# An attention and mixture-of-experts layer on one core: stage boundaries, buffers and bank assignment reworked in seven places

## The edit

In projection: four q buffers instead of two; the second batch's x goes to a place of its own and is loaded between the two halves of Wq; the transposes of the first batch use four banks instead of two, the low part of Wq's first half is made chunk by chunk, and the first product waits for each chunk; biases are loaded and negated two heads per batch; PE runs 28 transposes of the identity while the first layernorm runs. Between projection and attention: the query and key operands of attention lie over the transposed x of projection, and those of the first batch and head pair are loaded, and the constants set, during the projection of the last batch; attention waits for the remaining stores after it has begun. Between attention and output: the output block doesn't wait for the last store of oT before it begins; Wo is split in four parts instead of two, interleaved with the first rows; PE runs 14 transposes of the identity first. In output: the third shared weight is split at tile 3 instead of tile 30, and the last two tiles' x1 is made by two DVE operations instead of one of DVE and two of POOL. Shared expert: a bank for each of the four down products (three in routing), whose last chunk comes after the others of all tiles.

```diff
+            xT_queries = attention.enter_context(nc.sbuf_tensor("xT_queries", [P, 4 * S], F32R))
+            xT_keys = attention.enter_context(nc.sbuf_tensor("xT_keys", [P, 4 * (AHEAD + S)], F32R))
+            xT_queries_odd = attention.enter_context(nc.sbuf_tensor("xT_queries_odd", [P, 4 * S], F32R))
...
# stage_project
-        xT_hi = [sb(f"xT_hi{i}", [P, DC, S], F32R) for i in range(2)]
-        xT_lo = [sb(f"xT_lo{i}", [P, DC, S], F32R) for i in range(2)]
-        q_hi, q_lo = sb("q_hi", [P, 2, S], F32R), sb("q_lo", [P, 2, S], F32R)
+        xT_hi = [a[:].rearrange("p (c n) -> p c n", c=DC) for a in (xT_queries, xT_queries_odd)]
+        xT_lo = [xT_keys[:, 0:DC * S].rearrange("p (c n) -> p c n", c=DC), sb("xT_lo_odd", [P, DC, S], F32R)[:]]
...
+        xin.append(resident[:, at_end:at_end + TB * D].rearrange("p (t d) -> p t d", t=TB))
+        first_x_bank = x_bank + [bank(psum, 6), bank(psum, 7)]
...
             for j in range(2):
                 sp.dma_start(wq_stage[j], Wq[:, j * INNER // 2:(j + 1) * INNER // 2].rearrange("(c p) n -> p c n", p=P)
                              ).then_inc(wq_loaded[j], 16)
+                if j == 0:
+                    load_x(1, 2)
             sp.dma_start(wkv_stage, Wkv.rearrange("(c p) n -> p c n", p=P)).then_inc(wkv_loaded, 16)
-            sp.wait_ge(xT_full, DC)
-            load_x(1, 0)
-            sp.wait_ge(weights_lo, 2)
+            sp.wait_ge(weights_lo, DC + 1)
             load_x(2, 1)
...
-            for b in range(B - 3, B):
+            for b in range(B - 3, B - 1):
                 rows(b)
-            for k in range(2):
-                sp.wait_ge(q_stored[k], 16 * IC * B)
-            sp.wait_ge(k_stored, 16 * 2 * B)
+            for k in range(4):
+                sp.wait_ge(q_stored[k], 16 * IC // 2)
+            sp.wait_ge(k_stored, 16 * 2)
             sp.wait_ge(mask_stored, 16)
+            sp.wait_ge(proj_full, NP * (B - 1))
+            load_queries(sp, dram, operands, queries_loaded, 0, 0)
+            load_keys(sp, dram, operands, keys_loaded, 0)
+            sp.wait_ge(keys_cleared, 3)
+            load_mask(sp, dram, operands, keys_loaded, 0)
+            rows(B - 1)
...
             normalise(0)
-            lower_wq(0)
+            for c in range(DC - 1):
+                lower_wq(0, slice(c, c + 1))
+            split_low(0, 0, range(0, 2))
+            lower_wq(0, slice(DC - 1, DC))
+            split_low(0, 0, range(2, DC))
...
             step(B - 2, 0)
+            set_constants()
             step(B - 1, 1, split=False)
...
                     for c in range(DC):
+                        if first and n == 0:
+                            pe.wait_ge(xT_lo_ready, c + 1)
+                            pe.wait_ge(weights_lo, c + 1)
                         pe.matmul(out, hi[:, c, :], xT_hi[k][:, c, :], start=(c == 0), stop=False)
...
+            pe.wait_ge(ln_stats, 1)
+            for _ in range(28):
+                pe.transpose(proj_bank[0][:, 0:P], ident[:], ident[:])
             transpose_x(0, 0, range(DC))
...
# stage_attend
-            load_null(sp, null_key, 0, null_loaded)
-            load_queries(0, 0)
-            load_queries(0, 1)
+            load_queries(sp, dram, operands, queries_loaded, 0, 1)
+            for k in range(4):
+                sp.wait_ge(q_stored[k], 16 * IC * B // 2)
+            sp.wait_ge(k_stored, 16 * 2 * B)
...
             for k in range(2):
-                sp.wait_ge(o_stored[k], 16 * B * NH // 2)
                 sp.wait_ge(w_stored[k], 16 * B * WC)
...
# stage_output
-        WO_PARTS = [(0, 4), (4, IC)]
+        WO_PARTS = [(lo, lo + 2) for lo in range(0, IC, 2)]
-        SPLIT_AT = {0: 0, 1: 1, T - 2: 2}
+        SPLIT_AT = {0: 0, 1: 1, 3: 2}
+        ALONE = T - 2
...
+                if known(t) and t >= ALONE:
+                    if t == ALONE:
+                        dve.wait_ge(x1_steps, 2 * t)
+                    dve.scalar_tensor_tensor(out=x1[k][:], in0=out_bank[k], scalar=moments[:, k, 0:1], in1=g_rows[:],
+                                             op0=ALU.subtract, op1=ALU.mult).then_inc(x1_steps, 1)
+                    dve.wait_ge(x1_steps, 2 * t + 1)
+                    dve.wait_ge(x_loaded[k], 16 * m + 16)
+                    dve.scalar_tensor_tensor(out=x1[k][:], in0=x1[k][:], scalar=rstd[:, k:k + 1], in1=x_in[k][:],
+                                             op0=ALU.mult, op1=ALU.add).then_inc(x1_steps, 1)
+                    return
...
+            for _ in range(14):
+                pe.transpose(out_bank[0][:, 0:P], ident[:], ident[:])
             steps(pe, step)
...
# stage_shared
-        up_bank, y_bank = [bank(psum, k) for k in (4, 5)], [bank(psum, k) for k in (6, 7)]
+        up_bank, y_bank = [bank(psum, k) for k in (4, 5)], [bank(psum, k) for k in (0, 1, 6, 7)]
...
                 pe.wait_ge(h_lo_ready, SC * u + SC - 1)
-                for t in range(2):
-                    if u:
-                        pe.wait_ge(total_ready, TB * u + t - 1)
+                if u:
+                    pe.wait_ge(total_ready, TB * u)
+                for t in range(TB):
                     down(t, range(0, SC - 1))
                 pe.wait_ge(h_lo_ready, SC * u + SC)
-                for t in range(2):
+                for t in range(TB):
                     down(t, range(SC - 1, SC)).then_inc(y_full, 1)
-                for t in range(2, TB):
-                    pe.wait_ge(total_ready, TB * u + t - 1)
-                    down(t, range(0, SC)).then_inc(y_full, 1)
```

More of the change, by code:

```diff
@@ L105, in build @@
         wo_loaded = ctx.enter_context(nc.semaphore("wo_loaded"))
+        o_stored = [ctx.enter_context(nc.semaphore(f"o_stored{i}")) for i in range(2)]
         with ExitStack() as attention:
@@ L137, in build, with load_queries, load_keys, load_mask @@
         stage_shared(nc, dram, psum, ident, spare, shared, route, x1, x1_loaded, x1T, partial, out, ys_stored)
+def load_queries(eng, dram, operands, queries_loaded, b, hp):
+    queries, queries1 = operands[0][hp % 2], operands[1][hp % 2]
+    for dst, name in ((queries[0:DH], "q_hi"), (queries[DH:P], "q_lo"), (queries1[0:DH], "q_hi")):
+        eng.dma_start(dst.bitcast(F32), dram[name][bass.ds(b, 1), hp * P:(hp + 1) * P, :].rearrange(
+            "a (h d) s -> d (a h) s", d=DH)).then_inc(queries_loaded[hp % 2], 16)
+def load_keys(eng, dram, operands, keys_loaded, b):
+    keys, keys1 = operands[2], operands[3]
+    for dst, name in ((keys[0:DH], "k_hi"), (keys[DH:P], "k_hi"), (keys1[0:DH], "k_lo")):
+        eng.dma_start(dst[:, bass.ds(b % 2, 1), AHEAD:AHEAD + S].rearrange("p a s -> p (a s)").bitcast(F32),
+                      dram[name][bass.ds(b, 1)].rearrange("a p s -> p (a s)")).then_inc(keys_loaded, 16)
+def load_mask(eng, dram, operands, keys_loaded, b):
+    eng.dma_start(operands[3][DH:DH + 1, bass.ds(b % 2, 1), AHEAD:AHEAD + S].rearrange("p a s -> p (a s)").bitcast(F32),
+                  dram["mask"][:, bass.ds(b * S, S)]).then_inc(keys_loaded, 16)
+def load_null(eng, cond, dst, row, loaded):
+    for part in (slice(0, DH), slice(DH, P)):
+        eng.dma_start(dst[part, :], cond[row:row + 1, :].rearrange("a d -> d a"),
+                      allow_slow_non_contiguous=True).then_inc(loaded, 16)
 def load_x1(eng, dram, x1, b, k, x1_loaded):
@@ L216, in stage_project @@
         wq_stage = [wo_x1[:, 0:at].rearrange("p (c n) -> p c n", c=DC), wq_rest[:]]
+        q_hi, q_lo = [[first[:, i, :] for i in range(2)] + [wo_x1[:, (2 * i + half) * S:(2 * i + half + 1) * S].bitcast(F32R)
+                                                            for i in range(2)] for half, first in enumerate(q_first)]
         wkv_stage = wo_x1[:, at:at + DC * 2 * DH].rearrange("p (c n) -> p c n", c=DC)
@@ L228, in stage_project @@
         loaded = sem("small_inputs_loaded")
-        wq_loaded, wkv_loaded = [sem(f"wq_loaded{j}") for j in range(2)], sem("wkv_loaded")
+        wq_loaded, wkv_loaded = [sem(f"wq_loaded{j}") for j in range(2)], sem("wkv_and_second_x_loaded")
         bias_loaded = [sem(f"bias_loaded{i}") for i in range(TB)]
@@ L232, in stage_project @@
         weights_hi, weights_lo = sem("weights_hi"), sem("weights_lo")
-        x_loaded = [sem(f"x_loaded{i}") for i in range(2)]
-        ln_stats, ln_moments, ln_shifted, ln_rstd = sem("ln_stats"), sem("ln_moments"), sem("ln_shifted"), sem("ln_rstd")
+        x_loaded = [sem(f"x_loaded{i}") for i in range(2)] + [wkv_loaded]
+        ln_stats, ln_moments, rstd_steps = sem("ln_stats"), sem("ln_moments"), sem("rstd_steps")
         xn_ready = sem("xn_ready")
@@ L237, in stage_project @@
         proj_full, q_hi_ready, q_lo_ready = sem("proj_full"), sem("q_hi_ready"), sem("q_lo_ready")
-        q_stored = [sem(f"q_stored{k}") for k in range(2)]
-        k_lo_ready, k_stored, mask_stored = sem("k_lo_ready"), sem("k_stored"), sem("mask_stored")
+        k_lo_ready, mask_stored = sem("k_lo_ready"), sem("mask_stored")
+        null_split = sem("null_split")
```

(58 more changed lines are left out.)

187 lines of the change are left out of this document (92 added, 95 removed).

## What the kernel has to compute

```python
xn = layernorm(x, g_in)
q = (xn @ Wq) heads (16 x 64), scaled by 64 ** -0.5
k, v = split(xn @ Wkv)                     # one key/value head, plus a null key and value
attn = softmax(q @ k.T + bias, causal and masked)
x1 = x + layernorm((attn @ v) @ Wo, g_out)

scores = softmax((x1 @ wt.T + cond @ wg.T) / 2)          # 8 experts, the best 2, renormalised
y = sum of weight * ((leaky(x1 @ w_gate) * (x1 @ w_up)) @ w_down)   over the 2 experts
p = (leaky(x1 @ sw_gate) * (x1 @ sw_up)) @ sw_down       # shared expert
out = x1 + y + p
```

## Baseline

| | us |
|---|---|
| median of 3 runs | 1679.45 (1674.40 to 1686.86) |
| the profiled execution: time | 1681.98 |
| the profiled execution: span | 1680.2 |
| PE busy in it | 1583.4 (94%) |
| DVE, ACT, POOL busy | 974.8, 714.1, 748.5 |

### Profiler output for the unedited kernel

The page is one execution under the profiler, slowest core; times in us unless marked ns, Lnnn a source line. Parts: engine busy times, 40 slices in busy tenths (PEclk is TensorE's granted clock), DMA queues, the critical chain, the costliest instruction groups (busy, mean ns, idle before and its releaser), DMA issues. The chain is left out here.

```text
span 1680.2 us, 36541 instructions
## 1 busy us (share of the span) xinstructions
PE 1583.4 (94%) x10236; PEld 1330.0 (79%) x10237; DVE 974.8 (58%) x2954; ACT 714.1 (42%) x1823; POOL 748.5 (45%) x1305
## 2 busy tenths in 40 slices
PE   5899996999999999997999998999999999999999
PEld 4677885998888888896888886878777788778877
DVE  5544525777777777785655556843333343367564
ACT  3232324776777776775322222224333343322221
POOL 1000243786776776875555552342222222155220
PEclk9999998999999999998999998999999999999999
DMA  7576667876776866876557763053465633257431
GB/s 231 197 239 229 219 225 212 236 223 197 226 207 197 238 202 192 238 217 157 201 191 225 230 204 126 1 216 109 175 251 204 253 104 108 86 189 285 153 120 63
DMA packets 181388, 318.12 MB, mean 189 GB/s; under 512 B 17490, under 2 KB 65154, under 8 KB 179220
## 3 DMA queue, kind: packets, MB, share of 16 engines
q1 hardware_dynamic: 150946, 251.59, 46.8%
q0 software_dynamic: 11200, 35.73, 6.9%
q10 hardware_dynamic: 19122, 29.52, 5.1%
HBM read 195.38 MB, written 121.39 MB: 189 GB/s over the span
## 5 line engine op out<-in xcount | busy, mean ns | idle before, releaser
L816 DVE CUSTOM_DVE_ANT_0 scores<-psum,resident 128x514 f32<-128x514 f32 (+3 forms) x512 | 245.6, 489 | 96.1 <-issue 95.9
L890 ACT ACTIVATE probs<-scores,lowest 128x514 f32<-128x514 f32 (+3 forms) x512 | 283.1, 556 | 29.7 <-DVE lowest L816 24.6
L788 POOL TENSOR_SCALAR probs<-probs,rsums 128x512 f32<-128x512 f32 (+3 forms) x512 | 263.1, 524 | 0.0
L937 PE MATMUL psum<-keys,queries 128*128 (+4 forms) x640 | 219.2, 351 | 27.5 <-DMA queries_and_ones<-q_hi_d 17.7
L949 PE MATMUL psum<-ident,probs 128*128 128x128 f32 x1280 | 233.6, 282 | 1.6 <-POOL probs L788 1.2
L937 PE MATMUL psum<-keys_lo_and_mask,queries_and_ones 128*128 (+4 forms) x640 | 183.6, 296 | 0.0
L949 PEld LDWEIGHTS psum<-ident,probs 128*128 128x128 f32 x1280 | 150.2, 141 | 29.5 <-POOL probs L788 20.2
L969 PE MATMUL psum<-probsT,v_now 128*64 128x128 f32 x2560 | 169.4, 279 | 0.9 <-DVE probsT L831 0.9
L937 PEld LDWEIGHTS psum<-keys,queries 128*128 128x128 f32 x640 | 126.3, 197 | 34.6 <-issue 18.5
L969 PEld LDWEIGHTS psum<-probsT,v_now 128*64 128x64 f32 x2560 | 138.5, 138 | 14.5 <-issue 1.8
L899 ACT ACTIVATE probsT<-psum 128x512 f32<-128x512 f32 (+2 forms) x192 | 93.8, 489 | 113.9 <-PE psum L949 97.8
(11 more groups left out here) (244 smaller groups left out, 3698.1 us busy)
## 6 DMA issues: line engine op xcount, KB each, us to landing
ys_d<-y_out ACTq DMA_DIRECT2D x71, 256.0 KB, 2.0
q_hi_d<-q_hi SPq DMA_DIRECT2D x64, 256.0 KB, 2.4
q_lo_d<-q_lo SPq DMA_DIRECT2D x64, 256.0 KB, 2.7
queries<-q_hi_d SPq DMA_DIRECT2D x64, 256.0 KB, 3.7
queries<-q_lo_d SPq DMA_DIRECT2D x64, 256.0 KB, 4.2
queries_and_ones<-q_hi_d SPq DMA_DIRECT2D x64, 256.0 KB, 4.5
oT_d<-o_out SPq DMA_DIRECT2D x64, 256.0 KB, 2.3
o_in<-oT_d SPq DMA_DIRECT2D x32, 512.0 KB, 4.8
```

The costliest lines, as they stand in the source:

```text
L788: pool.tensor_scalar(out=row, in0=row, scalar1=rsums[:, n % RING:n % RING + 1], scalar2=1.0, op0=ALU.mult, op1=ALU.mult).then_inc(probs_sc ...
L816: dve.tensor_tensor_reduce(out=scores[n % 4][:, 0:CK[i]], in0=score_psum(n), in1=bias_of(resident, i, h), scale=1.0, scalar=3.0e38, op0=AL ...
L890: act.activation(probs[n % RING][:, 0:CK[i]], scores[n % 4][:, 0:CK[i]], ACT.Exp, bias=lowest[:, n % 4:n % 4 + 1], scale=-1.0, accum_out=s ...
L937: last = pe.matmul(whole[:, lo:hi], qs[hp % 2][:, n % 2, i * P:(i + 1) * P], ks[:, bass.ds((b % 2) * (AHEAD + S) + lo, hi - lo)], start=(p ...
```

## Measured

The edit saved 2.3% of the run time.

The changed kernel takes 1641.88 us (median of 4 runs, 1640.43 to 1645.06) against 1678.22 us of the kernel before (4 runs, 1674.40 to 1686.86): a ratio of 0.977 with a 95% interval of 0.975 to 0.9791, or 36.3 us less. The two profiled executions lie 40.2 us apart (spans of 1680.2 and 1640.0 us). PE's work is the same (1583.4 and 1581.2 us busy), so the gain is idle time of PE and time at its lower clock.

The account below looks back on a forecast made before the run. The prediction took PE, busy for 94% of the span, as the bound, with gains only where it idles or runs at the lower clock. Terms of 13, 7, 10, 2 to 3 and 3 us made about 36, less 2: 1645 us, range 1634 to 1660.

Parts of the forecast that it names:

- Projection, forecast 10 us: Projection: first product about 5 us sooner and the 5.5 us wait for the third batch's x gone, 10 us together.
- The 5 us to the first product: Start of projection: chunkwise waits, four banks and a warm PE bring the first product about 5 us sooner.
- The forecast's cause: Projection: four q buffers and smaller bias loads leave the queues free, removing the 5.5 us wait for the third batch's x.
- Start of attention, forecast 13 us: Between projection and attention: early loads leave some 2 us of PE's 13.2 us wait; with about 2 us from clock, 13 us.
- the 2 forecast: Start of attention: some 2 us of PE's 13.2 us wait was expected to remain after fetching operands during projection's last batch.
- The 2 us for the clock: Start of attention: about 2 us more from matmuls that ran at a mean clock of 0.69 after the gap.
- Start of output, forecast 7 us: Between attention and output: earlier first load (783.99 to about 781.5), finer Wo parts about 3 us, warm clock about 1.
- The term for the warm clock: Start of output: a warm clock saves about 1 us.
- End of output, forecast 2 to 3 us: End of output: two DVE operations in place of three on two engines give 2 to 3 us.
- A bank for each down product, forecast 3 us: Shared expert: separate banks remove 3.7 us of waits for total, of which 3 us are counted.
- The 2 us taken off for colliding transfers: Whole kernel: 2 us subtracted from the sum of about 36 us for transfers that now collide.
- The rival of the prediction: Second x delays Wq's second half, joints keep waits, totals bunch up: 1684 us; chances 0.06 within 1%, 0.02 slower.

## Review

### Why the prediction was right, and which of its terms were not

Forecast were 1645 us, 1634 to 1660; 1641.88 us came out. The bound was right (PE, whose idle time at the joints is what can be won), and the sum of the terms, about 36 us with 2 taken off, was near the 36.3 measured. Its distribution over the terms was not, and that the sum held is luck in part. Counted at the same instructions of the two profiled executions, projection gave 9 us more than forecast and the down products 2 more, the starts of attention and of output gave 5 less, another 5 were given back inside those two stages, and 3 came where nothing was forecast. These executions lie 40.2 us apart, 3.9 more than the medians; in which piece that excess lies is open.

**The main cause.** In projection the changed kernel wins 19.4 us of the 40.2 us between the two profiled spans: 3.9 before the first matmul and 15.5 between the first and the last. The kernel before had two q buffers, and ACT waited 31 times, 95.9 us in all, until a store had landed (5.1 us in two waits after). Behind ACT, DVE's fixed order let a late store delay the next x, and PE stood. One pair of the late stores was besides issued 2.8 us after its data were ready, behind a load of x in SP's queue. PE's idle time between the first and the last projection matmul was 9.6 us before and 1.9 after; the rest of the 15.5 is busy time, in part at the lower clock. Four buffers alone, put into the kernel before, took 14.1 of the 15.5 us (233.3 to 219.2) and brought the kernel from 1682.23 to 1669.34 us, a ratio of 0.9917 (0.989 to 0.9944); with two buffers put back the changed kernel took 1649.55 us. Of 64 q stores each, high and low, of 256 KB, half landed within 2.5 us in before, and the slowest in 8.4 us. The Trainium skill ("DMA: Bandwidth & Descriptors", section "Anatomy of one DMA — SWDGE (gpsimd) path") gives a fit for transfers from GpSimd's queue, by which 256 KB would take an estimated 2.6 us; the median here, on SP's queue, agrees, and the tail of 8.4 us, in the traffic of this stage, is what the two buffers couldn't hide.

**Projection, forecast 10 us: mis-sized, 19.4.** The 5 us to the first product came as told: ACT's first rounding starts at 20.29 us instead of 25.17 (3.9 us before the first matmul, and about 1 behind it, as its first matmuls no longer take 0.63 us each). The rest was taken from one row, PE's 5.5 us wait for the third batch's x, as if the wait were the loss. That row names the last link of a chain. The chain also held the clock down (a granted clock of 0.93 from 25 to 75 us before, 1.00 from 20 to 70 after) and came out again later: the first batch became 2.4 us shorter, the second 8.1 (35.0 to 27.0), the third 2.9, the fourth 1.3. The forecast's cause, that four buffers and smaller bias loads leave the queues free, was half of it. The queues did not come free: in the changed kernel the stores issued between 33.1 and 36.0 us still took 6.5 to 7.6 us to land, and the longer ring rides that out. With four buffers, biases loaded as before cost 1.8 us between the first and the last projection matmul. With two buffers they cost 5.0, by one execution each, while the kernels' medians, 1649.11 and 1649.55 us, are the same. Moving only DVE's work on the third x one place forward, in the kernel before, cut the wait from 5.5 to 1.3 us and the time from the first to the last projection matmul by 7.1 us (of which the kernel's median kept about 4), with no buffer and no load changed. The Trainium skill ("Perfetto Trace Analysis", section "Optimization Strategy") says that bubbles which repeat on the engine that should be saturated can mean too few buffers. Here they repeated on ACT, which isn't that engine: with two buffers in the changed kernel ACT still waited 92.3 us for stores, and projection lost only 3.8 us between its first and last matmul.

**Start of attention, forecast 13 us: 10.7 at the first score, less later.** PE's wait of 13.2 us went, but 3.8 us stayed between the last projection matmul and the first score (2.5 of them PE's own queue at the block boundary), in place of the 2 forecast. The 2 us for the clock turned into a loss: PE now starts early with pieces of work (2.9 to 3.7 busy us of each 4), and its clock was at the lower of its two levels (1.2 of 2.4 GHz) for about 14 us (a granted clock of 0.58, 0.50, 0.50 and 0.71 in four stretches of 4 us), where it had been low for some 5 us of work before. By attention's end the lead had shrunk by 3.1 us. With the first loads put back into attention the first score came 8.3 us later after projection, but the first output matmul only 4.3 us: about half of what the early loads win is given back within attention. How the give-back divides between the clock and attention's transfers was not isolated.

**Start of output, forecast 7 us: 4.4.** The first load came sooner as told (3.0 us after the last burst of weighing, 5.0 before), and the wait for oT_lo fell from 11.4 to 2.2 us, in part because 14 transposes and PE's queue fill that time now. The term for the warm clock failed: the transposes ended at 758.1, PE began again at 760.35 at 0.4 us a matmul, and from 761.2 to 764.5 its matmuls took 0.63 us, the lower level. The first twelve matmuls took 4.4 us from the first start to the next one, against 4.5 before: 0.1 us in place of 1.

**End of output, forecast 2 to 3 us: 2.4 at the gap, 0.6 in all.** Two operations on DVE shortened the gap from 12.07 to 9.65 us. But output itself gave back 1.8 us; of this some 1.4 us go with the third shared weight's split, which now stands at tile 3: POOL's lead of 31.4 us at tile 3 was 30.0 at tile 4. The place of the split was not tried by itself.

**A bank for each down product, forecast 3 us: 5.1.** The waits of 0.7 us for `total` went, but the interval from one batch of the shared expert to the next shrank from 33.69 to 32.65 us, 1.03 us in each of five. A wait of 0.74 us also holds back the weight loads behind it (in before, PEld waited for the same `total` for 6.4 us in six waits), so the wait row understated its price. The new banks and the new order of the last chunks came together, and no run parts them.

**Not forecast: 3.1 us** between the first routing matmul and the last shared-expert block, 1.5 in routing, where the third bank for the down products lies, and 1.6 in the expert tiles. Neither was tried by itself, nor were the two sets of identity transposes and the early load of the second x.

The 2 us taken off for colliding transfers stand by themselves in no run. The rival of the prediction, that the second x would delay the second half of Wq, didn't come about: the first batch became 2.4 us shorter. Nor did the joints keep their waits, and the totals don't bunch up at the end: from the last matmul to the end of the span it is some 3.2 us in both kernels.

### What to carry to other kernels

A wait row names the link of a chain that came last; before it is priced, follow the program order of the engine it names back to the first wait there, here a store on another engine 14 us earlier, and see whether a longer ring or another order breaks the chain, as either may do and their gains don't add up. A joint that is closed with early loads can be worth less than its wait, as here, where the work behind it then started in pieces: read the granted clock of the stretches behind it, and the lead again at the end of the block. And a short wait that repeats in a dense run of matmuls can cost more than its row says, as here, where the weight loads behind it waited too.

### What was not expected of the hardware

- At attention's start PE was at the upper clock again some 5 us after its first score in the kernel before, and only some 14 us after it in the changed kernel, which starts 3.8 us after projection's last product and works in pieces.
- At the start of output the clock stood at its upper level for the first three matmuls after a gap of 2.2 us, and then fell for some 3 us while PE was busy without a break.
- Taking away five waits of 0.7 us of PE, with a new order of the chunks, was worth 5.1 us of span.
